# Four casts per head between VectorE and ScalarE in a multi-head graph attention kernel

## The edit

Steps 1, 3, 6 and 8 of the ten, the roundings to bf16, are issued by ScalarE as activations (Copy) and no longer by VectorE. For head 0 they stand ahead of ScalarE's first signs; for head h + 1 they follow the signs of the pair at which VectorE had them. The semaphore chain `part` runs through both engines. ScalarE's loop over pairs of heads is one shorter, with its last pair written out.

```diff
@@ -1156,7 +1156,7 @@
 
         @block.scalar
         def _(act):
-            def signs(pair, k):
+            def signs(pair, k, coming, hp):
                 n, h, t0, cnt = unit(pair, k)
                 act.wait_ge(f_here[k % 2], (n - k % 2) * 8 + 16)
                 for jp in range(PAIRS):
@@ -1169,12 +1169,25 @@
                         nc.scalar.activation(sign[:, (k * PAIRS + jp) % S_RING, i, 0:cnt * P // 4].bitcast(I8),
                                              f1_row[:, k % 2, 0:cnt * P], ACT.Sign,
                                              bias=m.f2[:, h, j:j + 1]).then_inc(sign_made, 1)
+                    s = k % 4 * 3 + (jp - 6) // 2
+                    if coming is not None and jp in (6, 8, 10) and s in (1, 3, 6, 8):
+                        round_values(coming, hp, s)
 
             free = act.alloc_register(f"{name}a_free")
             act.reg_mov(free, 0)
-            with act.Fori(0, H // 2) as pair:
+            def round_values(h, hp, s):
+
+                x, q = s // 5, s % 5 // 2
+                act.wait_ge(part, h * STEPS + s)
+                nc.scalar.activation(parts[:, hp, :, x, q * E:(q + 1) * E], rest[:], ACT.Copy).then_inc(part, 1)
+
+            for s in (1, 3, 6, 8):
+                round_values(0, 0, s)
+            with act.Fori(0, H // 2 - 1) as pair:
                 for k in range(BODY):
-                    signs(pair, k)
+                    signs(pair, k, pair * 2 + k // 4 + 1, (k // 4 + 1) % 2)
+            for k in range(BODY):
+                signs(H // 2 - 1, k, H - 1 if k < 4 else None, 1)
 
         @block.vector
         def _(dve):
@@ -1234,6 +1247,8 @@
             def cut_values(h, hp, s):
 
                 x, s5 = s // 5, s % 5
+                if s5 in (1, 3):
+                    return
                 if s == 0:
                     dve.wait_ge(ones_ready, 1)
                     dve.wait_ge(v_here, h * 16 + 16)
@@ -1245,12 +1260,8 @@
                 if s5 == 0:
                     scale = (m.b, m.u)[x][:, h].rearrange("p (t o) -> p t o", o=1).broadcast_to([P, T, E])
                     ins = v.tensor_tensor(rest[:], V[:], scale, ALU.mult)
-                elif s5 == 1:
-                    ins = v.tensor_copy(first, rest[:])
                 elif s5 == 2:
                     ins = v.tensor_tensor(rest[:], rest[:], first, ALU.subtract)
-                elif s5 == 3:
-                    ins = v.tensor_copy(second, rest[:])
                 else:
                     ins = v.tensor_tensor(third, rest[:], second, ALU.subtract)
                 ins.then_inc(part, 1)
```

## The program it belongs to

```python
Wh = jnp.einsum('nd,hdo->hno', x, W)
f1 = jnp.einsum('hno,ho->hn', Wh, a1)
f2 = jnp.einsum('hno,ho->hn', Wh, a2)
e = jax.nn.leaky_relu(f1[:, :, None] + f2[:, None, :], negative_slope=ALPHA)
e = jnp.where(adj[None, :, :] > 0, e, NEG_INF)
attention = jax.nn.softmax(e, axis=-1)
h_prime = jnp.einsum('hnm,hmo->hno', attention, Wh)
...
x = _layernorm(x + _L2_gnn_ref(...), axis=-1)
x = _layernorm(x + _L3_gnn_ref(...), axis=-1)
```

## Baseline

| what | value |
|---|---|
| median of three runs | 3731.03 us (3730.05 to 3732.73) |
| the profiled execution, its own time | 3731.12 us |
| its span in the profile | 3729.3 us |
| TensorE products, busy | 3236.8 us (87%) |
| VectorE, busy | 2495.8 us (67%) |
| ScalarE, busy | 2038.0 us (55%) |
| GpSimd, busy | 235.6 us (6%) |
| products of layer 2's attention, first to last | 1457.8 to 2407.1 us |
| products of layer 3's attention, first to last | 2648.3 to 3597.5 us |
| the casts at lines 1249 and 1253, four for each head | 1.03 us each |

### Profiler output for the unedited kernel

One profiled execution on the slowest core, in us unless ns is written; L12 is line 12 of the kernel. 1 busy time (PEld: TensorE's weight loads), 2 busy tenths in 40 slices (PEclk: granted clock), 3 DMA queues, 4 the chain that ended last, 5 costly groups with the idle time before them and its releaser, 6 DMA issues. The chain is left out here.

```text
span 3729.3 us, 86789 instructions
## 1 busy us (share of the span) xinstructions
PE 3236.8 (87%) x29815; PEld 3010.1 (81%) x29815; DVE 2495.8 (67%) x5089; ACT 2038.0 (55%) x2712; POOL 235.6 (6%) x330
## 2 busy tenths in 40 slices
PE   7989995769999976999999999809699999999950
PEld 5867773659999965999999999807599999999950
DVE  1335552667777777776767776598777777777668
ACT  1223331333333345777877778535687788877831
POOL 0013331210000031000000000004000000000000
PEclk9999996889999987999999999959799999999985
DMA  2236562641110062101111010177111011110024
GB/s 82 90 115 183 169 180 65 194 123 38 31 33 27 31 201 79 34 24 30 36 33 32 22 32 25 34 211 221 44 32 35 21 33 36 32 32 23 22 73 155
DMA packets 254484, 271.96 MB, mean 73 GB/s; under 512 B 134029, under 2 KB 166078, under 8 KB 254139
## 3 DMA queue, kind: packets, MB, share of 16 engines
q1 hardware_dynamic: 205499, 178.80, 18.0%
q10 hardware_dynamic: 48640, 88.62, 6.5%
HBM read 178.31 MB, written 89.04 MB: 72 GB/s over the span
## 5 line engine op out<-in xcount | busy, mean ns | idle before, releaser
L1313 PE MATMUL L2a_acc<-L2a_parts,L2a_above 128*128 128x195 bf16 x5408 | 939.4, 248 | 37.3 <-DVE L2a_above L1208 37.3
L1313 PE MATMUL L3a_acc<-L3a_parts,L3a_above 128*128 128x195 bf16 x5408 | 939.7, 248 | 36.5 <-DVE L3a_above L1208 36.5
L1315 PE MATMUL L3a_acc<-L3a_parts,L3a_below 128*128 128x195 bf16 x5408 | 939.7, 250 | 0.0
L1315 PE MATMUL L2a_acc<-L2a_parts,L2a_below 128*128 128x195 bf16 x5408 | 939.4, 250 | 0.0
L1169 ACT ACTIVATE L2a_sign<-L2a_f_row,L_f 128x896 int8<-128x896 f32 (+1 forms) x832 | 746.6, 976 | 211.7 <-DVE L2a_below L1200 200.5
L1169 ACT ACTIVATE L3a_sign<-L3a_f_row,L_f 128x896 int8<-128x896 f32 (+1 forms) x832 | 746.8, 976 | 210.9 <-DVE L3a_below L1200 200.0
L1313 PEld LDWEIGHTS L2a_acc<-L2a_parts,L2a_above 128*128 128x128 fp8e4 x5408 | 533.6, 99 | 39.2 <-issue 38.6
L1313 PEld LDWEIGHTS L3a_acc<-L3a_parts,L3a_above 128*128 128x128 fp8e4 x5408 | 533.8, 99 | 38.4 <-issue 37.8
L1315 PEld LDWEIGHTS L2a_acc<-L2a_parts,L2a_below 128*128 128x128 fp8e4 x5408 | 528.3, 98 | 0.4
L1315 PEld LDWEIGHTS L3a_acc<-L3a_parts,L3a_below 128*128 128x128 fp8e4 x5408 | 528.3, 98 | 0.4
L506 PE MATMUL ag_pA<-zs,ag_maskT 128*128 128x512 f32 x1352 | 381.8, 420 | 0.0
(11 more groups left out here) (265 smaller groups left out, 4724.9 us busy)
## 6 DMA issues: line engine op xcount, KB each, us to landing
ag_adj<-in_adj SPq DMA_DIRECT2D x200, 192.0 KB
L2a_f_row<-r_scratch SPq DMA_DIRECT2D x16, 448.0 KB
L3a_f_row<-r_scratch SPq DMA_DIRECT2D x16, 448.0 KB
L2f_sums<-sums_scratch SPq DMA_DIRECT2D x26, 260.0 KB
L3f_sums<-sums_scratch SPq DMA_DIRECT2D x26, 260.0 KB
self_scratch<-pi_self ACTq DMA_DIRECT2D x26, 256.0 KB, 2.1
ag_self<-self_scratch ACTq DMA_DIRECT2D x26, 256.0 KB
y_scratch<-ag_y ACTq DMA_DIRECT2D x26, 256.0 KB, 2.4
```

The lines of the kernel that those rows point to most:

```text
L1313: nc.tensor.matmul(acc[:, r % 8, 0:COLS], high[:, slot, j % 2, i * P:(i + 1) * P], parts[:, hp, j, 0], start=j == 0, stop=False)
L1315: last = nc.tensor.matmul(acc[:, r % 8, 256:256 + COLS], low[:, slot, j % 2, i * P:(i + 1) * P], parts[:, hp, j, 1], start=False, stop=j = ...
```

## A guess before measuring

TensorE was taken to set the end, except at each attention stage's opening, where head 0's cutting chain decides. Terms of 2.6, 0.7, 0.2 and 1.0 us sum to 4.5 a stage, 9 in two: 3740 us, 8 in 10 between 3735.5 and 3744.

## Measured

| what | before | after |
|---|---|---|
| median | 3731.03 us | 3739.70 us |
| lowest and highest | 3727.59 and 3736.14 us | 3736.57 and 3743.14 us |
| the profiled execution, its own time | 3731.12 us | 3738.61 us |
| its span | 3729.3 us | 3736.8 us |

The account below looks back on a forecast made before the run.

Parts of the forecast that it names:

- Casts of the other heads cost and give nothing: Attention after each opening: casts of heads 1 to 7, hidden behind TensorE's products, cost and give nothing on moving to ScalarE.
- The slower cast: Each stage's opening, head 0: ScalarE casts 1690 elements in 1.69 us, 0.65 more than now; 2.6 us for four.
- Crossings between engines: Each stage's opening, head 0's cutting chain: eight crossings between engines at roughly 0.1 us add 0.7 us.
- The place of the first signs: Each stage's opening: ScalarE's first signs move behind its last cast, two of 1.03 against VectorE's 1.92; some 0.2 us more.
- The second pair's 1.0 us: Just after each stage's first products: the second pair of signs takes 2.06 us instead of 1.07, another 1.0 us.
- The rival of the forecast: TensorE's four later selection waits, 9.7 us a stage, vanish with lighter VectorE: about 3721 us; faster by over 0.2%: 0.03.

## Afterwards

### Why the prediction was right, and where its terms were off

**The total.** 3740 us was forecast and 3739.70 us measured. The forecast was 4.5 us lost at the opening of each of the two layers and nothing elsewhere: 2.6 for four slower casts, 0.7 for crossings between the engines, 0.2 for the later first signs and 1.0 for the later second pair of signs. The traces show the first product 3.7 us later in each layer, counted from the first scaling: 21.46 us against 17.75, 7.4 us in the two. The medians differ by 8.7 us (by the ratio's interval, 6.3 to 12.3), so the openings are most of it; the remaining 1.3 us may be scatter or the later second pair, on which more below. The place and the sign of the loss were reasoned out. That the total came out within 0.3 us is luck: in each layer the crossings, 0.7 us too high, and the casts, 0.2 too high, were made up for by the first signs, 1.1 us too low, and the measured 8.7 us is itself uncertain by 3 us.

**The main cause, outright.** The loss lies at the start of each layer's attention, where TensorE stands still until head 0's values are cut into parts and the first selections are made. The four casts of that head stay in this chain on an engine that takes 1.63 us for each instead of 1.04, and ScalarE's first signs, which used to be made during the cutting, now come behind its last cast. The first costs 2.4 us a layer, the second 1.3. With head 0's casts alone put back on VectorE, the kernel took 3731.47 us, 0.9995 of the kernel before (0.9986 to 1.0004). With head 0's casts alone on ScalarE it took 3739.92 us, 1.0023 of it (1.0013 to 1.0033).

**Casts of the other heads cost and give nothing: right.** VectorE's selections do wait for signs now, 35.9 us in layer 2 where it was 0.9. With head 0's casts back on VectorE and those of heads 1 to 7 left on ScalarE, those waits were still 28.1 us in layer 2 and 33.4 in layer 3, and no time was lost. VectorE works ahead of TensorE through a ring of eight pairs of tiles, and it kept that lead: its waits for TensorE in layer 2 (of the selections "below" and of the reductions) went only from 270.4 to 264.4 us. The new waits fill the time that the casts left free on VectorE: from layer 2's first product to its last, VectorE was busy 645.0 us where it had been 667.8. Nor did the freed time, 33 us a layer by the casts' own lengths (32 of 1.03 us), give anything back, because TensorE sets the pace there.

**The slower cast: right, 2.4 us against 2.6 forecast.** The rate of 0.83 ns an element, read from the signs' two widths, holds; the fixed part is smaller than a sign's, so a cast took 1.63 us and not 1.69. The Trainium skill, page "ScalarE: Activation LUTs", section "What ACT_TABLE_LOAD costs", gives 0.833 ns an element and 186 ns fixed for an activation with immediate scale and bias, and 93 ns more for a scale or bias in memory. By that the cast would take 1594 ns, an estimate; this trace has a mean of 1626. The signs carry their bias in memory and the casts do not, which would account for the 0.06 us between 1.69 and 1.63; no run varied it. The Trainium skill, page "VectorE: DVE Perf Modes", section "The perf-mode tier table", gives a float32 copy in on-chip memory the twofold rate on VectorE, 1227 ns for 2048 elements. In proportion that is 1012 ns for 1690, an estimate; the casts here took 1029 to 1045 ns, which agrees with it.

**Crossings between engines: wrong, nothing against 0.7 us.** Eight crossings were priced at "roughly the 0.1 us from a selection's end to the first product". The step that failed took the time between VectorE and TensorE (0.14 us in the trace) as the price of a crossing between VectorE and ScalarE, and counted it on top of what two steps on one engine leave between them. A ScalarE cast starts 0.03 us after the end of the VectorE step before it, and the next VectorE step 0.04 us after the cast, about what two steps on VectorE leave between them (0.04 us).

**The place of the first signs: wrong, 1.3 us against 0.2.** The step that failed was "two of 1.03 against VectorE's last subtraction of 1.92": two signs, one pair, only just longer than the subtraction beside them. It supposed that TensorE's first product needs the signs of one pair. The order of VectorE's work makes it need two: the selection "below" of the second pair stands ahead of "above" of the first. With the first signs made in gaps between the casts, all casts still on ScalarE, the opening fell from 21.46 to 20.11 us. With all casts on VectorE and only the signs held back, it rose from 17.75 to 19.68 us, 0.55 of that from a later start that this run alone had.

**The second pair's 1.0 us: the wait came, and its cost is about that, but not proven.** The forecast had TensorE's second pair of signs 1.0 us later. TensorE waits 1.05 us for it and not 0.26. It also runs its first products at the lower of the clock's two levels (0.50 of full, 1.2 GHz), before and after the change, and in layer 2 for longer after it. The windows of the kernel before, counted from layer 2's first product (columns: window, its us, then busy us and count for TensorE's products, its weight loads, VectorE, ScalarE and GpSimd, then granted clock, DMA share, GB/s):

```profile
1457.80:1462.00 4.20, 3.94 (x24) 3.35 (x25) 4.14 (x8) 4.20 (x6) 0.00 (x0) 0.50 0.00 0
1462.00:1470.00 8.00, 8.00 (x93) 7.99 (x92) 7.15 (x10) 8.00 (x10) 0.00 (x0) 0.99 0.01 2
```

The same windows of the kernel after, 4.4 us later:

```profile
1462.20:1466.40 4.20, 3.15 (x19) 2.59 (x20) 2.32 (x4) 4.20 (x6) 0.00 (x0) 0.50 0.00 0
1466.40:1474.40 8.00, 8.00 (x79) 7.75 (x78) 6.53 (x10) 8.00 (x10) 0.00 (x0) 0.82 0.01 2
```

In these 12.2 us the changed kernel runs 19 products fewer, 1.6 us at the 0.086 us of one at full clock. Layer 3 does not repeat it: 108 products in the first 12.2 us against 111, and the clock rises 4.8 us after the first product against 5.1. Only all six kernels' traces together show a pattern. Where the first signs are late (the change, head 0's casts alone on ScalarE, the signs held back) the first 12.2 us of a layer hold 93 to 108 products, 100 in the mean; where they are early (the kernel before, head 0's casts back on VectorE, the signs in the gaps) 107 to 122, 114 in the mean. Fourteen products are 1.2 us. The ranges overlap a little, and each kernel has one trace, so this is a likely size and no proof.

The stretch from first to last product can't show a microsecond in one trace: over the six it lies between 947.7 and 951.2 us. One reason is that the granted clock falls to 0.50 for 3.4 us at one or two places inside a layer, as the last section tells, which costs about 1.7 us each time. In layer 2 the kernel before has two such falls and the changed one has one, and that hides the 1.6 us. All three kernels with head 0's casts on ScalarE have one in layer 2, the other three have two; whether that is chance or belongs to the change stays open.

**The rival of the forecast falls.** It held that TensorE's four later waits for the selections, 9.7 us a layer, are starvation that a lighter VectorE would end. In the changed kernel VectorE is rid of 33 us of casts in a layer, and these waits are 9.8 us: 1.05 for the second pair and 3.3, 2.7 and 2.7 at three places, which were 3.2, 3.1 and 3.2. At the one place that was followed, the selections that TensorE needed had ended 11 us before its wait did (the last section).

### What to carry to other kernels

An operation moved to an idle engine is priced separately at each place where it runs. In a steady state bound by another engine it was free even at 1.6 times the length (56 casts), while in the serial prologue ahead of the first product its extra length counted in full (8 casts, 0.59 us each). Where an engine takes on work in a prologue, look also at what it used to do there in advance: behind the move, the late first signs cost 1.3 us a stage, and with them in the gaps between the casts 1.35 us came back. And read the consumer's program order, not only its data: the selection of a second pair ahead of the first pair's last step made the first product wait for two pairs of signs.

### What the runs showed of the hardware

- Handing work back and forth between VectorE and ScalarE by a semaphore cost almost nothing: 0.03 to 0.04 us from the end of one step to the start of the next, as between two steps on one engine.
- ScalarE began its first sign 0.09 us before the recorded end of the cast ahead of it (1457.02, against 1455.47 + 1.64 us). The Trainium skill, page "ScalarE: Activation LUTs", section "What ACT_TABLE_LOAD costs", has back-to-back activations overlap by about 93 ns; the trace agrees.
- TensorE stands still for 2.7 to 3.3 us three times in each attention stage of all six kernels, at each return to the start of its loop over pairs of heads. The waits view names VectorE's selection "above", but for the one that ends at 1696.87 us in the kernel before, the selections for the two pairs that the unit's first block needs had ended by 1685.63 us, and the reductions of the tiles before it by 1694.32. So it was neither of these at that place. What it is was not tried.
- After such a wait the granted clock sometimes falls to 0.50 for 3.4 to 3.6 us and sometimes does not, in the same kernel: twice in each layer before the change, once in layer 2 and twice in layer 3 after it, and after 21 of the 36 waits in all six traces. The wait's length does not tell which: one of 2.74 us was followed by such a fall and one of 3.32 us was not. That may be part of the scatter of 8.6 us between the lowest and the highest time of the kernel before.
